# Another order of the preamble of a fused graph-convolution and FFN kernel

### What is the reference?

```python
def gcn(x, src, dst, W, b):            # x is layernorm(x); self loops are added to the edges
    deg = segment_sum(1, dst); dinv = rsqrt(deg)
    h = x @ W                           # 10000 x 1024 by 1024 x 1024
    return relu(segment_sum(h[src] * (dinv[src] * dinv[dst]), dst) + b)

def ffn(x, U1, V1, b1, U2, V2, b2):     # x is layernorm(x); rank 256, hidden 64
    return (gelu((x @ U1) @ V1 + b1) @ U2) @ V2 + b2

x = x + gcn(layernorm(x), src, dst, W, b)
x = x + ffn(layernorm(x), U1, V1, b1, U2, V2, b2)
```

### What was edited?

GpSimd forms the low parts of W's first four blocks only once VectorE's `digits` are done. `norms` is written with other operations: each of its `tensor_scalar` is gone or is a `scalar_tensor_tensor` (with a constant kept in SBUF, `magic`). VectorE's low parts of the FFN's matrices move from the preamble into the first step, and ScalarE's copies of `b2` to an earlier place. In step -1 VectorE now takes tile 0's low part ahead of the rest of tile 1's coefficients and rows, and in step 0 TensorE starts product 0 ahead of tile 1's `neighbours`. In the programs of GpSimd, VectorE and TensorE, the ones with the branch, it is turned round, so that `main(False)` stands first.

```diff
 # GpSimd, preamble
+            pool.memset(magic[:, :], 0x5F3759DF).then_inc(magic_ready, 1)
+            pool.wait_ge(digits_ready, 1)
             for k in range(4):
                 split_low(k)
...
 # ScalarE, preamble
             for k in range(5):
                 split_w(k)
+            act.wait_ge(b2_in, 32)
+            act.wait_ge(h_one, 2)
+            for row in (64, 96):
+                act.copy(uv2_b[row:row + 1, :], b2_t[row:row + 1, :]).then_inc(b2_hi, 1)
             act.wait_ge(u1T_ps, 1)
...
             act.copy(uv2_a[:, :], ps_q[:, :]).then_inc(uv_ready, 1)
-            act.wait_ge(b2_in, 32)
-            act.wait_ge(h_one, 2)
-            for row in (64, 96):
-                act.copy(uv2_b[row:row + 1, :], b2_t[row:row + 1, :]).then_inc(uv_ready, 1)
...
                 if isinstance(m, int) and number(m, j) == -1:
-                    order = [(2, high_rows), (1, high_part), (2, own_rows)]
+                    order = [(1, high_part), (2, high_rows), (2, own_rows)]
...
 # VectorE, preamble
             def norms(loops):
-                inverse_root(deg[:, 0:NT], dinv_a[:, :], dinv_y[:, :], chain)
-                chain(dve.tensor_scalar(dinv[:, :], dinv_y[:, :], 1.0 / ROOT, None, ALU.mult))
-                chain(dve.tensor_tensor(dinv2[:, :], dinv[:, :], dinv[:, :], ALU.mult))
-                dve.tensor_scalar(own_sc[:, :], dinv2[:, :], loops / ROOT, None, ALU.mult)
-                return dve.tensor_scalar(own_bi[:, :], dinv2[:, :], -loops / ROOT, None, ALU.mult)
+                v, a, y = deg[:, 0:NT], dinv_a[:, :], dinv_y[:, :]
+                chain(dve.scalar_tensor_tensor(y.bitcast(I32), v.bitcast(I32), -0.5, magic.to_broadcast([P, NT]), ALU.mult, ALU.add))
+                chain(dve.tensor_tensor(a, y, y, ALU.mult))
+                chain(dve.tensor_tensor(a, a, v, ALU.mult))
+                chain(dve.scalar_tensor_tensor(y, a, 3.0, y, ALU.subtract, ALU.mult))
...
+                chain(dve.scalar_tensor_tensor(dinv[:, :], a, 80.0, y, ALU.add, ALU.mult))
+                dve.scalar_tensor_tensor(own_sc[:, :], dinv[:, :], loops / ROOT ** 3, dinv[:, :], ALU.mult, ALU.mult)
+                return dve.scalar_tensor_tensor(own_bi[:, :], dinv[:, :], -loops / ROOT ** 3, dinv[:, :], ALU.mult, ALU.mult)
...
-            dve.wait_ge(uv_ready, 4)
-            dve.tensor_tensor(uv1[:, :, 1, :], ps_t[:, 0:KC * FF].rearrange("p (k f) -> p k f", k=KC),
-                              uv1[:, :, 0, :].bitcast(F32), ALU.subtract).then_inc(uv_part, 1)
-            dve.tensor_tensor(uv2_b[96:97, :], b2_t[96:97, :], uv2_b[96:97, :].bitcast(F32),
-                              ALU.subtract).then_inc(uv_part, 1)
...
 # VectorE, steps
+            def statistics(m, j):
+
+                dve.wait_ge(x_in[j], m * 16 + 16)
+                for h in range(2):
+                    dve.bn_stats(ln_st[:, 1, h, :], x_t[:, j, h * H2:(h + 1) * H2])
+                dve.wait_ge(g_in[j], m * 16 + 16)
+                for h in range(2):
+                    ins = dve.bn_stats(ln_st[:, 2, h, :], g_t[:, j, h * H2:(h + 1) * H2])
+                return ins
...
-            def uv2_low():
-
+            def uv_low():
+
+                dve.wait_ge(b2_hi, 2)
+                dve.tensor_tensor(uv2_b[96:97, :], b2_t[96:97, :], uv2_b[96:97, :].bitcast(F32),
+                                  ALU.subtract).then_inc(uv_part, 1)
+                dve.wait_ge(uv_ready, 1)
+                dve.tensor_tensor(uv1[:, :, 1, :], ps_t[:, 0:KC * FF].rearrange("p (k f) -> p k f", k=KC),
+                                  uv1[:, :, 0, :].bitcast(F32), ALU.subtract).then_inc(uv_part, 1)
+                dve.wait_ge(uv_ready, 2)
                 dve.tensor_tensor(uv2_b[0:FF, :], ps_q[0:FF, :], uv2_a[0:FF, :].bitcast(F32),
                                   ALU.subtract).then_inc(uv_part, 1)
...
                     if filling:
-                        coefs(m, j)
-                        neighbour_rows(0, 1)
+                        uv_low()
                     tm, tj = tile(m, j, 1)
                     if exists(tm, tj):
                         if over:
                             general(tm, tj)
                         mix(tm, tj, over)
                     if filling:
-                        uv2_low()
+                        statistics(0, 1).then_inc(coef_link, 1)
+                        low_part(0, 0)
+                        coefs(m, j, measured=True)
+                        neighbour_rows(0, 1)
+                        return
...
 # GpSimd, VectorE, TensorE: the branch
-            with dve.If(over > 0):
+            with dve.If(over < 1):
+                main(False)
+            with dve.Else():
                 main(True)
-            with dve.Else():
-                main(False)
...
 # TensorE, steps
+                    if isinstance(m, int) and number(m, j) == 0:
+                        product(*now, 0, CUTS[1])
+                        neighbours(*after)
+                        if over:
+                            general(*after)
+                        product(*now, CUTS[1], CUTS[2])
+                        turn_y(*after)
+                        product(*now, CUTS[2], 6 * KC)
+                        return
```

More of the change, by code:

```diff
@@ L110, in gcn_ffn @@
         small = [shared[:, 18 * D + 512 + i * 80:18 * D + 512 + i * 80 + NT] for i in range(6)]
-        empty, nb_from, dinv_a, dinv_y, dinv2, _ = small
+        empty, nb_from, dinv_a, dinv_y, _, _ = small
         deg = shared[:, 18 * D + 912:18 * D + 912 + 2 * HT]
@@ L139, in gcn_ffn @@
         slot_row = sb("slot_row", [P, HT], F16)
+        magic = shared[:, 18 * D + 992:19 * D].bitcast(I32)[:, 0:1]
         carry = sb("carry", [P, 1], F32)
@@ L200, in gcn_ffn @@
         w_hi_ready, w_lo_ready, w_lo_top = sem("w_hi_ready"), sem("w_lo_ready"), sem("w_lo_top")
-        b2_in, uv_part = sem("b2_in"), sem("uv_part")
+        b2_in, uv_part, b2_hi, magic_ready = sem("b2_in"), sem("uv_part"), sem("b2_hi"), sem("magic_ready")
         diag_ready, carry_ps = sem("diag_ready"), sem("carry_ps")
@@ L300, in _ @@
             sp.dma_start(b_all, b.rearrange("(o n) -> o n", o=1).broadcast_to([P, D])).then_inc(b_all_in, 16)
-            sp.wait_ge(uv_ready, 4)
             load(0, 2)
-            sp.wait_ge(uv_part, 2)
+            sp.wait_ge(uv_part, 1)
             load(0, 3)
@@ L492, in _ @@
             over = pool.value_load(over_i[0:1, 0:1], min_val=0, max_val=1)
-            with pool.If(over > 0):
+            with pool.If(over < 1):
+                main(False)
+            with pool.Else():
                 main(True)
-            with pool.Else():
-                main(False)
         @block.scalar
@@ L724, in norms @@
             def norms(loops):
-                inverse_root(deg[:, 0:NT], dinv_a[:, :], dinv_y[:, :], chain)
-                chain(dve.tensor_scalar(dinv[:, :], dinv_y[:, :], 1.0 / ROOT, None, ALU.mult))
-                chain(dve.tensor_tensor(dinv2[:, :], dinv[:, :], dinv[:, :], ALU.mult))
-                dve.tensor_scalar(own_sc[:, :], dinv2[:, :], loops / ROOT, None, ALU.mult)
-                return dve.tensor_scalar(own_bi[:, :], dinv2[:, :], -loops / ROOT, None, ALU.mult)
+                v, a, y = deg[:, 0:NT], dinv_a[:, :], dinv_y[:, :]
[3 more added lines that the diff above has]
+                chain(dve.scalar_tensor_tensor(y, a, 3.0, y, ALU.subtract, ALU.mult))
+                chain(dve.tensor_tensor(a, y, y, ALU.mult))
+                chain(dve.tensor_tensor(a, a, v, ALU.mult))
+                chain(dve.scalar_tensor_tensor(a, a, 40.0 / 3.0, a, ALU.subtract, ALU.mult))
+                chain(dve.scalar_tensor_tensor(dinv[:, :], a, 80.0, y, ALU.add, ALU.mult))
+                dve.scalar_tensor_tensor(own_sc[:, :], dinv[:, :], loops / ROOT ** 3, dinv[:, :], ALU.mult, ALU.mult)
+                return dve.scalar_tensor_tensor(own_bi[:, :], dinv[:, :], -loops / ROOT ** 3, dinv[:, :], ALU.mult, ALU.mult)
             dve.wait_ge(deg_ps, 1)
@@ L733, in _ @@
                                     ps_z[:, H2 + 256:H2 + 256 + 2 * HT].rearrange("p (t h) -> p h t", h=2), 2.0, None, ALU.add))
+            dve.wait_ge(magic_ready, 1)
             norms(2.0).then_inc(dinv_ready, 1)
@@ L754, in links, with coefs @@
                 return link
-            def coefs(m, j):
+            def statistics(m, j):
[6 more added lines that the diff above has]
+                return ins
+            def coefs(m, j, measured=False):
                 ft, fj = tile(m, j, -1)
@@ L762, in coefs @@
                 ft, t = number(ft, fj), number(am, aj)
-                link = links(coef_link, (number(m, j) + 2) * LINKS)
+                start = (number(m, j) + 2) * LINKS
                 which = range(0 if ffn else 1, 3 if ahead else 1)
                 cols = slice(which[0], which[-1] + 1)
[L766 to L778, removed]
+                if measured:
+                    link = links(coef_link, start + 1)
+                    dve.wait_ge(coef_link, start + 1)
```

(34 more changed lines are left out.)

### Where does the old version spend its time?

The page is one execution under the profiler, slowest core; times in us unless marked ns, Lnnn a source line. Parts: engine busy times, 40 slices in busy tenths (PEclk is TensorE's granted clock), DMA queues, the critical chain, the costliest instruction groups (busy, mean ns, idle before and its releaser), DMA issues. The chain is left out here.

```text
span 1307.1 us, 21601 instructions
## 1 busy us (share of the span) xinstructions
PE 1248.8 (96%) x6530; PEld 1056.5 (81%) x6530; DVE 1062.4 (81%) x2784; ACT 704.6 (54%) x888; POOL 772.4 (59%) x589
## 2 busy tenths in 40 slices
PE   4489999999999999999999999999999999999995
PEld 3368888888888888888888888888888888888883
DVE  8777888888888888888888888888888888888852
ACT  2336555555555555555555555555555555555542
POOL 6546666665666666556666665666666556666532
PEclk9689999999999999999999999999999999999996
DMA  6212222222222222222222222222222222222100
GB/s 233 76 43 68 95 76 80 83 97 83 80 97 82 81 79 95 88 80 81 96 78 82 90 97 80 82 90 84 79 81 98 90 83 81 98 80 82 52 33 34
DMA packets 39958, 109.96 MB, mean 84 GB/s; under 512 B 12428, under 2 KB 13516, under 8 KB 39926
## 3 DMA queue, kind: packets, MB, share of 16 engines
q1 hardware_dynamic: 26022, 89.03, 18.8%
q0 software_dynamic: 13904, 20.55, 5.3%
HBM read 89.48 MB, written 41.00 MB: 100 GB/s over the span
## 5 line engine op out<-in xcount | busy, mean ns | idle before, releaser
L1037 PE MATMUL ps_z<-w_lo,yt_hi 128*128 128x512 f32 x1264 | 508.3, 402 | 0.0
L1037 PE MATMUL ps_z<-w_hi,yt_hi 128*128 128x512 f32 x1264 | 504.6, 399 | 0.8 <-DVE yt_lo L852 0.7
L1037 PE MATMUL ps_z<-w_hi,yt_lo 128*128 128x512 f32 x1264 | 496.0, 392 | 0.0
L409 POOL TENSOR_TENSOR gn_r<-shared,in_tile 128x1024 fp32r<-128x1024 f32 x79 | 189.1, 2394 | 354.0 <-issue 273.9
L1037 PEld LDWEIGHTS ps_z<-w_hi,yt_hi 128*128 128x128 f32 x1264 | 238.0, 188 | 53.6 <-DVE yt_lo L852 1.5
L1037 PEld LDWEIGHTS ps_z<-w_hi,yt_lo 128*128 128x128 f32 x1264 | 238.8, 189 | 46.8
L1037 PEld LDWEIGHTS ps_z<-w_lo,yt_hi 128*128 128x128 f32 x1264 | 239.1, 189 | 39.8
L416 POOL TENSOR_TENSOR xt_r<-shared,xt_r 128x1024 fp32r<-128x1024 f32 x79 | 190.1, 2407 | 111.7 <-ACT shared L566 111.7
L831 DVE TENSOR_TENSOR shared<-ps_z,shared 128x512 f32<-128x512 f32 x158 | 109.3, 692 | 130.1 <-PE ps_z L1037 130.1
L424 POOL TENSOR_TENSOR shared<-shared 128x1024 f32<-128x1024 f32 x79 | 189.2, 2394 | 5.4 <-ACT shared L551 5.4
L557 ACT ACTIVATE shared<-shared,f_bi,f_sc 128x1024 f32<-128x1024 f32 x79 | 98.3, 1245 | 117.3 <-DVE f_bi L792 117.3
(11 more groups left out here) (177 smaller groups left out, 1781.7 us busy)
## 6 DMA issues: line engine op xcount, KB each, us to landing
shared<-in_x SPq DMA_DIRECT2D x78, 512.0 KB, 3.3
out<-shared SPq DMA_DIRECT2D x78, 512.0 KB, 2.6
shared<-in_L_gnn_W SPq DMA_DIRECT2D x8, 512.0 KB, 6.8
shared<-in_x,idx_src POOLq DMA_INDIRECT x79, 4.3
g_dinv<-dinv_dram,idx_dinv POOLq DMA_INDIRECT x79, 3.2
shared<-in_L_ffn_U SPq DMA_DIRECT2D x1, 1024.0 KB, 7.1
shared<-in_L_ffn_V SPq DMA_DIRECT2D x1, 1024.0 KB, 10.6
shared<-in_L_gnn_b SPq DMA_DIRECT2D x1, 512.0 KB, 4.2
```

The source lines that it names most:

```text
L409: pool.tensor_tensor(gn_r[:, :], gn_t, gn_hi_t.bitcast(F32), ALU.subtract).then_inc(gn_lo, 1)
L1037: mm = pe.matmul(ps_z[:, h * H2:(h + 1) * H2], y_part, w_part, start=(k == 0 and part == 0), stop=last)
```

### How fast was the old version?

| | before |
|---|---|
| median of 3 runs | 1310.92 us (1309.28 to 1310.95) |
| profiled execution | 1308.98 us, span 1307.1 us |
| TensorE (PE) matmul busy | 1248.8 us, 96% |
| VectorE (DVE) busy | 1062.4 us, 81% |
| ScalarE (ACT) busy | 704.6 us, 54% |
| GpSimd (POOL) busy | 772.4 us, 59% |
| mean granted TensorE clock | 0.976 |

### What was predicted before the run?

TensorE is never free in the middle, so the first product's start and the first two tiles decide: 18 us earlier, less about 4 us waiting after product 0, net 13.5 us, 1310.9 to 1297.5 us, range 1292 to 1303 us.

### What happened to the run time?

Faster: a run takes 0.58% less time than it did.

| | before | after |
|---|---|---|
| median | 1309.28 us (1309.02 to 1310.95, 5 runs) | 1301.74 us (1300.61 to 1303.91, 5 runs) |
| ratio | | 0.9942, 95% interval 0.993 to 0.9955 |
| profiled span | 1307.1 us | 1300.3 us |
| first matmul of product 0 | 73.15 us | 59.22 us |
| issue of the last store | 1304.67 us | 1296.27 us |

With five runs in place of three, the median of the kernel before is 1309.28 us instead of 1310.92. The kernel is 7.5 us faster, inside the range and a little over half of the 13.5 us forecast. Product 0 starts 13.93 us earlier, but the last store is issued only 8.40 us earlier, and the span is only 6.8 us shorter. So three things have to be explained: the 13.93 us, the 5.5 us lost behind it, and the 1.6 us lost at the very end.

A forecast was written before the change was run, and what follows sets the result against it.

The forecast's parts named there:

- 4.26 us of waiting, 1.9 us of subtractions and 2 us of branch: VectorE before the first statistics: wait for b2 copies and subtractions leave the path; about 2 of 3.30 us also goes.
- The middle: TensorE from 90 to 600 us: never free, 509.61 of 510 us busy, work per tile unchanged by the change.
- The start: Product 0's first matmul, at the end of VectorE's preamble: 18 us earlier, from 73.15 to near 55 us.
- The rewritten first operation of the norms: VectorE's preamble, L629, held 5.39 us by two GpSimd subtractions: writing it in another form saves some 5 us.
- The later start of W's first low parts: GpSimd's first low parts move behind VectorE's L660 (held 2.37 us) and a second such operation: some 4 us saved.
- The new order of the first steps: Tile 1's statistics and rows go behind tile 0's product: the mix at 67.48 us comes some 2 us earlier.
- The holding back: ScalarE's and TensorE's own preamble, the products of the FFN's matrices, then holds the start back a little.
- The handover: After product 0: tile 2's rows come late, since tile 1's are made during product 0; TensorE waits about 4 us.
- the placing of the ordinary program: Ahead of the first statistics: ordinary program no longer the far branch, so about 2 us of 3.30 us should go.
- The way to a slower kernel: In the loop: new placing of the programs costs fetches, 17 turns of about 1 us, giving 1315 us; 4% slower.

### Why was the prediction right in its direction and too high in its size?

**The main cause.** The kernel is faster because VectorE no longer waits, between W's low parts and tile 0's statistics, for ScalarE's copies of the FFN's matrices. That change made alone on the kernel before (with the waits of SyncE and TensorE that hang on those matrices moved to suit) took it from 1309.61 to 1303.50 us. With only VectorE's subtractions and ScalarE's copies put back in the changed kernel, it took 1308.77 us against 1301.74, 7.0 us more (four of those ten runs lie near 1307 us, so 5 us at the least). In the trace, 9.5 us lay between the end of W's last low part and the first statistics (45.19 to 54.69 us), and none lies there now. Of these, 8.0 us go with the move alone, which also brings the idle time by "issue" down from 3.30 to 1.45 us; the rest goes with the turned branch, as 1.39 us of idle time come back when it alone is turned back. The prediction had the parts of this as 4.26 us of waiting, 1.9 us of subtractions and 2 us of branch, 8.2 us: slightly low for this stretch. What it missed is that the subtractions do not vanish, and that is counted below.

**The middle.** That TensorE is busy without a gap from 90 to 600 us, so that only the start counts, held: 510.00 of 510 us busy after the change, and the lead at tile 3's turn, 8.68 us, was still 8.40 us at the last store.

**The start, 18 us forecast, 13.93 us measured.** The terms of the prediction add up to 19.2 us; it took off 1.2 us for the preamble of ScalarE and TensorE. This is the first step that failed, and the first two terms below are where it lost most.

- The rewritten first operation of the norms was to save 5 us. It saved none: 5.39 us before, 5.42 us after. Both forms took that long beside GpSimd's two subtractions. With those subtractions put behind the norms it took 0.24 us. The Trainium skill, SBUF — State Buffer, section "Who interferes with whom", says that a VectorE instruction with two SBUF inputs contends with a GpSimd instruction that reads SBUF, and that the one that issues first has the shared ports for the whole of its instruction. The trace agrees on what is held: the new form has two inputs in SBUF and was held 5.42 us, while the five operations of 1.4 us that read one of their two inputs from PSUM were not held by the subtractions beside them. It differs in how long and by whom: the operation was held through two subtractions, 4.67 us together, and by the records it had started 0.65 us ahead of the first of them. Taken together the rewritten norms end only some 0.4 us sooner.
- The later start of W's first low parts was to save 4 us. It saved 4.3 us between 7 and 12 us of the timeline and gave 2.2 us back at 19.5 us, where another small operation now meets the same subtractions: 2.1 us net. With only GpSimd's new wait (for VectorE's `digits`) taken out, product 0 started 2.10 us later and the kernel took 1304.19 us.
- The new order of the first steps was to bring tile 0's mix 2 us earlier. Between the statistics and the mix 1.86 us were gained, but that is a net of two larger sizes. With the order alone undone, the mix came 4.09 us later (57.64 against 53.55 us). Against that stand the FFN's subtractions: the prediction took them off the path, but with their move made alone the statistics started 8.03 us earlier and product 0 only 5.19 us earlier, as three subtractions (3.0 us) now stood ahead of the mix. With the new order they no longer set the time, since VectorE waits 1.87 us behind them all the same.
- The holding back did come, as this wait of 1.87 us, but not from where the prediction had it. ScalarE was done with the FFN's matrices at 45.86 us and idle for 2.83 us before tile 0's rows; the mix waited for TensorE's `neighbours` of tile 0, and these for GpSimd's part of that tile's rows, which ended at 52.24 us.

The sum of the parts as measured is 2.1 + 0.4 + 9.5 us to tile 0's statistics and 1.9 us more to its mix (53.55 against 67.48 us), 13.9 us.

**The handover, 4.5 us forecast, 5.25 us measured.** The prediction said that tile 2's rows would come late and TensorE wait about 4 us behind product 0. It waits 3.30 us by the profile. Most of another 1.0 us is no loss but work that has changed its place: tile 1's neighbours stood ahead of product 0 before and lie inside it now, so that 13.93 us overstates the lead by as much. The granted clock falls behind the wait: it was 1.00 (the 2.4 GHz level) from 66.0 to 74.4 us, then TensorE was idle, and it was 0.50 (the 1.2 GHz level) from 77.75 to 80.5 us and 1.00 again from 80.9 us. Twelve matmuls behind the wait take 3.72 us instead of 2.74 us (from the start of product 1 to tile 2's turn), 0.63 us each at first and 0.39 us later, and tile 2's two neighbour matmuls 1.02 us instead of 0.46 us. Some 0.6 us come back by tile 3's turn, in part because a wait of 0.39 us of the kernel before is not there. So the lead falls from 13.93 to 8.68 us. What the prediction did not see is that this takes back all of what the new order of the first steps had brought: with that order undone the kernel took 1300.75 us, product 0 started 4.08 us later, and the last store was still issued 0.99 us earlier. The difference in time, 1 us, is near the spread of the runs, so the order gains nothing that the runs show, and is not shown to lose.

**The end, not forecast: 1.6 us.** The prediction counted the placing of the ordinary program as a gain of 2 us and saw a danger only in its loop. The loop has no cost (a tile takes 15.32 us in both kernels). But the engines now jump over the other program at the end: seven packets of instructions are loaded from 1285 us on instead of one (before, from 1290 us on), the last store lands 3.0 us after its issue instead of 1.9 us, and the span ends 4.0 us after that issue instead of 2.4 us. With the branch turned back alone, one packet is loaded at the end and six instead of one between 30 and 50 us, the first statistics came 1.4 us later and the span ended 2.7 us after the last issue, for 1302.57 us. So the placing moves the loads, and 1.3 us of the end with them; in all it is worth 0.8 us by the medians, which is within the spread of the runs. The Trainium skill, Advanced Engine Details and Errata, section "ISA Cache", says that an engine's cache of instructions has 32 KB (128 KB on TensorE), with lines of 16 KB, and only two of them. No run here shows its size, only that the loads come at the end when the unused program stands behind the ordinary one. That these loads are what delays the store's landing is inferred from their coming together, in the changed kernel and four of its variants (2.9 to 3.4 us), while with the unused program first it was 1.9 to 2.2 us in three kernels; it was not tested by itself. The later landing is 1.1 us of the 1.6 us; what makes the rest, between the landing and the end of the span, stays open.

**The way to a slower kernel** that the prediction named, some 17 us of fetches in the loop, did not come; no row had shown such a price.

So the sum is 13.93 us at the start, less 5.25 us at the handover, less 0.3 us in the middle and less 1.6 us at the end: 6.8 us of span, 7.5 us by the medians.

### What carries over to other kernels?

Where an engine works through a preamble in order, look for the wait in it whose result is not needed by what follows, and move the work behind that wait to where its result is first used: here that one move was most of the gain. An earlier start of the bottleneck engine is worth only what its second and third tile can keep up with; follow the lead from tile to tile before counting it. And the operation that another engine held was cured here by moving the other engine's work, not by rewriting the operation, and a hold that was moved away came back in part at the next operation that met the same neighbour.

### What did the runs show that was not expected?

- A hold can go both ways. When GpSimd's last two subtractions were put behind the norms, they ran beside VectorE's own two: VectorE's took 4.51 us instead of 2.35 us and GpSimd's 6.55 us instead of 4.67 us: 6.7 us from the start of the first to the end of the last (35.10 to 41.83 us), near the 7.0 us that the two pairs take one after the other.
- The held first operation of the norms starts 0.65 us ahead of the record of the first of GpSimd's subtractions (32.62 against 33.27 us), though it needs only 0.24 us. The indirect DMA that GpSimd issues just before did not hold it when the subtractions were moved away; the start of a GpSimd record seems to be late, which is left open.
- With the unused program first, VectorE is idle by "issue" for 1.4 us ahead of tile 0's statistics where W's low parts stand directly before them (1.39 and 1.45 us in two kernels), and for 3.30 us in the kernel before, where a wait and short operations do. What makes the difference was not tested.
- Kernels with the same order of the first steps differ in where the granted clock falls and rises in the first tiles. The kernel without GpSimd's wait had a mean granted clock of 0.73 from 79.8 to 91 us, the changed kernel 0.86 from 77.7 to 89 us. It was 2.10 us behind at product 0 and 3.47 us behind at tile 2's turn (85.96 against 82.49 us). So a difference of about 1 us between these kernels can come from there.
